# A two-layer vision transformer on eight cores: probabilities turned by matrix transposes, experts in 32-row column tiles, joint routing, moved warming calls

## The chip, the cores and the metric

One Trainium2 chip, all 8 cores. Each core computes 4 of the 32 images and holds all the weights it needs; the cores exchange nothing. The metric is the device time in microseconds of the slowest core, as the median of several runs.

## What is computed

A patch embedding (37 tokens with the class token, width 256), then two post-norm layers. Layer 0 has causal attention with 16 heads of 16 and a mixture of 8 experts of which each token takes two; layer 1 has causal attention with 16 heads of 64 and a feed-forward whose activations and weights are quantised. After each of the four parts comes a layer norm of `h + part(h)`.

```python
# attention (layer 1; layer 0 the same with heads of 16)
a = jnp.einsum('nhtd,nhsd->nhts', q, k) / math.sqrt(q.shape[3])
a = jnp.where(causal_forbidden[None, None], -jnp.inf, a)
a = jax.nn.softmax(a, axis=3)
y = jnp.einsum('nhts,nhsd->nthd', a, v).reshape(a.shape[0], t, -1)
# experts (layer 0)
logits = jnp.einsum('btd,ed->bte', x, Wr)
top_vals, top_idx = jax.lax.top_k(logits, K)          # K = 2 of E = 8
w = jax.nn.softmax(top_vals, axis=-1)
...
expert_out = jnp.einsum('becd,edf->becf', expert_in, We)   # at most C = 14 tokens each
out = jnp.einsum('btk,btkd->btd', w, gathered)
# feed-forward (layer 1)
g = bitlinear(x, w_gate); u = bitlinear(x, w_up)      # weights to -1, 0, 1; activations to 8 bits
h = jnp.square(jax.nn.relu(g)) * u
return bitlinear(h, w_down)
```

## The kernel before

Everything is written by hand for five engines, each with its own instruction list at the end of its function in `vit_tower`, and semaphores between them. There is no scheduler: an engine runs its list in order and stops at a wait until the semaphore is there. SyncE issues all loads at the start in one queue: patches with the embedding weights, constants, the layer 0 attention weights, `v1w`, the four parts of the experts' weights, then gate, the first half of `qk1w`, up, the second half, down, `o1w`.

The four images stand in two pairs (g = 0, 1), two images of a pair (a = 0, 1) on partitions 0 to 36 and 64 to 100, so that a tile has 101 rows (GT). The norms, the routing and the feed-forward go pair by pair. Attention goes in two halves of heads (b = 0, 1), each for all four images, in two PSUM banks. The table `FILLINGS` gives each result its bank or banks in the order in which they are filled; `claim` waits, on TensorE, for whoever drains what was there.

Softmax before. `masks` and `scores0` or `scores1` fill the scores of a half, rows being queries (kind `s0`, `s1`). VectorE takes the row maxima (`row_max`). TensorE computes the scores again with keys as rows (`st0`, `st1`), turns the small tile of maxima (`max_flip`), VectorE spreads it over the heads (`keep_nmax`), and TensorE subtracts it in the bank by a matrix product with ones (`less_max`). ScalarE's `exponentials` then write the turned probabilities `pt` directly from the bank, and `mix0` or `mix1` multiply them with the values. Layer 0 divides by the row sum after mixing (`normalise0`, the sum coming from a column of ones in `v0`). Layer 1 subtracts maximum and logarithm of the row sum: `less_rows`, `exp1`, `row_sum`, `log1`, `take_log` come ahead of its `max_flip`.

Experts before. Per pair, `choose_*` find the two best experts and `places` (a product with a triangle) the slot; `dispatch` gathers the tokens of all four images into 64-column groups, `experts` multiplies each group as stationary operand of 64 columns by the expert's 256 columns, two experts on the two halves of PSUM's partitions; `spread_flip` turns the gated places, and `combine` adds the results to the residual in `acc`. `sum_sizes(i)` on TensorE adds up what ScalarE's `size_sum(i, half)` summed of the three feed-forward weights, `ternary_mean`, `ternary_round` and `ternary_keep` quantise them; these fill gaps. `keep_warm(n, bank)` issues n products of ones by 512 columns whose result nobody reads. They stand ahead of `project0`, ahead of each `residual_moe`, and among the feed-forward's calls.

Matrix products in float32 appear as two records each in the trace (so 4 calls are 8 records), bf16 and fp32r ones and transposes as one. All matrix products have the line of the helper `mm`.

Of the kernel before, what the change touches and what calls it, by code (L numbers as in the profile page):

```python
# [44 lines left out]
WARM_Q = 6  # L45
HP = H // 2
SLOTS = E * CAP
TAKEN = 100.0
# [5 lines left out]
C_MASK, C_BEFORE = 128, 128 + 2 * S  # L54
C_PARITY = C_BEFORE + GT
C_PICK = C_PARITY + 4
C_IOTA = C_PICK + 8
# [13 lines left out]
    ("tok", 0, 0), ("tok", 1, 1), ("q0", 0, 2), ("k0", 0, 3), ("v0", 0, 4), ("s0", 0, 6, 7), ("s0", 1, 0, 1),  # L71
    ("st0", 0, 2, 3), ("st0", 1, 4, 5), ("y0", 0, 7), ("y0", 1, 1), ("o0", 0, 6), ("o0", 1, 0), ("t0", 0, 2), ("t0", 1, 3),
    ("h1t", 0, 4), ("h1t", 1, 5), ("logit", 0, 2), ("logit", 1, 3), ("acc", 0, 6), ("acc", 1, 0), ("place", 0, 7), ("place", 1, 1),
# [6 lines left out]
    ("down", 0, 5), ("down", 1, 0))  # L80
BANKS_OF = {f[0:2]: f[2:] for f in FILLINGS}
KINDS = list(dict.fromkeys(f[0] for f in FILLINGS)) + ["nt0", "nt1"]


def vit_tower(nc, consts, xw, qk0w, v0w, o0w, we, qk1w, v1w, o1w, wg, wu, wd, out):
    ctx = ExitStack()
    with ctx:
# [12 lines left out]
        mask_f = cst[0:GT, C_MASK:C_MASK + 2 * S]  # L100
        before_f = cst[0:GT, C_BEFORE:C_BEFORE + GT]
        parity, half_of = cst[:, C_PARITY:C_PARITY + 2], cst[:, C_PARITY + 2:C_PARITY + 4]
        pick_f = cst[:, C_PICK:C_PICK + 8]
# [8 lines left out]
        mask_b = sb("mask_b", [GT, 2, S], BF16)  # L112
# [43 lines left out]
        q0, q0_of = sb("q0", [128, KD, T]), sb("q0_of", [128, 2, KD, T])  # L156
# [115 lines left out]
        def nmax_ps(layer, b):  # L272
            return bank_of(f"s{layer}", b)[:, 300:300 + IMG * SLOT]

        def drained_when(kind, n):

            if kind in ("q0", "k0"):
                return drained[kind], 3
# [1206 lines left out]
```

## Time and profile before

| | us |
|---|---|
| median of 3 runs | 117.91 (116.45 to 118.08) |
| the profiled execution | 117.28 |
| its span on the slowest core (core 4) | 115.2 |
| spans of the eight cores | 110.3 to 115.2 |
| TensorE busy on core 4 | 92.6 (80%) |
| VectorE, ScalarE, GpSimd busy | 52.1, 45.7, 13.9 |

All times that follow are us from the start of the span on core 4 of the profiled execution. A row of the timeline is one instruction or several alike in one: its start, its duration, the engine, the line in the kernel, the operation, what it writes and reads, and in brackets how long the engine was idle before and what ended that. PE is TensorE, DVE VectorE, ACT ScalarE, POOL GpSimd. The granted clock of TensorE is given as a share of full speed.

### The profile page before, as it was taken

Reading aid. Unit: us, or ns where it says so; the run is one execution under the profiler, and the core shown is the slowest. Engines: PE = TensorE matmul, PEld = TensorE weight load, DVE = VectorE, ACT = ScalarE, POOL = GpSimd, SP = SyncE. Lnnn points to the kernel's source line nnn. Section 1 sums busy time; section 2 is a strip of 40 time slices with the busy share of each in tenths; the row PEclk is TensorE's granted clock in tenths of the full one; section 3 lists DMA queues with packets and bytes.
Section 4 is the critical chain, followed back from the end, with each engine's and each line's share of the span. In section 5 each row is a group of like instructions: output and inputs, shape, how many; then the busy total and the mean of one; then the engine's idle time right before and its main releaser. Section 6 shows DMA issues by size and latency. Waiting matters only on the chain.

```text
span 115.2 us, 2671 instructions; the slowest of 8 cores (110.3 to 115.2 us)
## 1 busy us (share of the span) xinstructions
PE 92.6 (80%) x1108; PEld 67.3 (58%) x1108; DVE 52.1 (45%) x151; ACT 45.7 (40%) x79; POOL 13.9 (12%) x41
## 2 busy tenths in 40 slices
PE   6958999778929969895898799889699765999800
PEld 6954986367525656573568689656447633444800
DVE  1004236654266056225109453393400188599971
ACT  5000452252315014953939919529702100765200
POOL 8700000000120000002303000000000035500040
PEclk9999999975595579999589999999859996799996
DMA  3899999999999700000000000000000000000002
GB/s 86 222 211 336 347 327 330 297 296 293 350 357 414 290 11 0 0 6 0 3 0 0 0 6 0 6 0 6 0 0 6 0 0 0 0 0 0 0 3 91
DMA packets 3691, 12.37 MB, mean 107 GB/s; under 512 B 352, under 2 KB 1504, under 8 KB 3040
## 3 DMA queue, kind: packets, MB, share of 16 engines
q1 hardware_dynamic: 3680, 12.21, 33.0%
q8 instruction: 8, 0.13, 0.5%
q14 instruction: 3, 0.02, 0.1%
HBM read 11.95 MB, written 0.26 MB: 106 GB/s over the span
## 4 chain that ended last, share of the span: by engine, by line
PE 53%; DVE 17%; ACT 11%; DMA 6%; issue 6%; POOL 1%; SPq 1%; POOLq 1%; DVEq 0%
PE psum L370 49%; DMA cst<-in_consts 6%; PE psum L380 3%; ACT ff_raw L876 3%; DVE nmax_t L1005 2%; SPq L345 1%; ACT space_xw L780 1%; DVE stats L1018 1%; ACT space_w L780 1%; ACT L838 1%; DVE hmax L1164 1%; DVE space_vo L1160 1%; DVE wq L1222 1%; POOL rstd L1342 1%; DVE h L1033 1%
## 5 line engine op out<-in xcount | busy, mean ns | idle before, releaser
L1342 POOL TENSOR_TENSOR rstd<-var_eps,mhalf 101x1 f32<-101x1 f32 x8 | 4.5, 561 | 81.8 <-DVE var_eps L1028 55.7
L370 PE MATMUL psum<-ones_b 128*128 128x512 bf16 x30 | 9.5, 445 | 0.0
L370 PE MATMUL psum<-space_vo,o1t 128*101 128x256 f32 x32 | 8.9, 433 | 0.8 <-DVE o1t L1060 0.8
L370 PE MATMUL psum<-space_xw 64*37 64x37 f32 (+1 forms) x280 | 7.3, 208 | 2.6 <-DMA space_xw<-in_xw 1.2
L370 PE MATMUL psum<-h2t,space_qk 128*128 128x148 f32 x64 | 8.6, 290 | 0.5 <-ACT h2t L780 0.5
L370 PEld LDWEIGHTS psum<-h2t,space_qk 128*128 128x128 f32 x64 | 8.1, 188 | 0.7 <-issue 0.7
L370 PEld LDWEIGHTS psum<-space_xw 64*37 64x37 f32 (+1 forms) x280 | 6.1, 118 | 4.3 <-DMA space_xw<-in_xw 1.5
L370 PEld LDWEIGHTS psum<-space_vo,o1t 128*101 128x101 f32 x32 | 5.8, 186 | 2.8 <-DVE o1t L1060 0.7
L876 ACT ACTIVATE ff_raw<-ff_raw,magic_t,winv 128x1024 f32<-128x1024 f32 x6 | 7.3, 1244 | 0.0
L801 ACT ACTIVATE pt<-psum 101x592 f32<-101x592 f32 x4 | 2.7, 678 | 10.0 <-PE psum L370 10.0
L870 ACT ACTIVATE wq<-ff_raw 128x1024 bf16<-128x1024 f32 x6 | 6.3, 1058 | 0.0
L370 PE MATMUL psum<-wq,xqt 128*101 128x512 bf16 x16 | 5.3, 489 | 0.8 <-issue 0.8
L1018 DVE BATCH_NORM_STATS2 stats<-psum 101x6 f32<-101x256 f32 x6 | 2.6, 428 | 6.9 <-PE psum L370 6.9
L370 PE MATMUL psum<-v1w_hi,h2t_hi 128*101 128x512 f32 x8 | 4.0, 503 | 1.5 <-POOL h2t_lo L1348 1.5
L1005 DVE TENSOR_TENSOR nmax_t<-psum,cst 64x592 f32<-64x592 f32 x4 | 3.1, 766 | 4.6 <-PE psum L475 4.6
L370 PEld LDWEIGHTS psum<-ones_b 128*128 128x128 bf16 x30 | 3.3, 114 | 2.9 <-issue 1.3
L983 DVE TENSOR_REDUCE nmax<-psum 101x16 f32<-101x592 f32 x4 | 3.0, 770 | 4.2 <-PE psum L370 4.2
L780 ACT ACTIVATE q<-psum 128x296 f32<-128x296 f32 x1 | 0.4, 417 | 10.6 <-PE psum L370 10.6
L370 PE MATMUL psum<-we_raw,xs 128*64 128x256 f32 x32 | 3.9, 384 | 0.8 <-issue 0.8
L370 PE MATMUL psum<-ones_b,few_ones 128*32 128x64 bf16 x72 | 3.6, 230 | 1.1 <-DVE ones_b L1227 1.1
L370 PEld LDWEIGHTS psum<-wq,xqt 128*101 128x101 bf16 x16 | 2.4, 164 | 3.3 <-issue 2.2
L880 ACT ACTIVATE space_qk<-psum 101x512 f32<-101x512 f32 x2 | 1.2, 597 | 8.0 <-PE psum L370 8.0
(170 smaller groups left out, 183.9 us busy)
## 6 DMA issues: line engine op xcount, KB each, us to landing
we_raw<-in_we SPq DMA_DIRECT2D x4, 512.0 KB, 12.1
space_qk<-in_qk1w SPq DMA_DIRECT2D x2, 1024.0 KB, 22.1
space_vo<-in_v1w SPq DMA_DIRECT2D x1, 1024.0 KB, 10.5
ff_raw<-in_wg SPq DMA_DIRECT2D x1, 1024.0 KB, 17.1
ff_raw<-in_wu SPq DMA_DIRECT2D x1, 1024.0 KB, 22.1
ff_raw<-in_wd SPq DMA_DIRECT2D x1, 1024.0 KB, 25.6
space_vo<-in_o1w SPq DMA_DIRECT2D x1, 1024.0 KB, 25.3
space_xw<-in_xw SPq DMA_DIRECT2D x2, 404.0 KB, 4.5
```

Of the source, the lines that this page charges most:

```text
L345: sp.dma_start(xw_t[:, c, :], xw[:, c, :]).then_inc(w_in[f"xw{i}"], 16)
L370: return nc.tensor.matmul(o, l, r, start=first, stop=last)
L380: last = nc.tensor.transpose(ps[0:size, i * step:i * step + GT], src[:, i * size:(i + 1) * size], (ident if id_ is None else id_)[0:GT, 0:GT])
L780: return nc.scalar.activation(o, i, ACT.Copy, scale=scale)
L801: nc.scalar.activation(pt[:, 2 * b:2 * b + 2, :, 0:S], half_banks(f"st{layer}", b), ACT.Exp).then_inc(drained[f"st{layer}"], 1)
L870: nc.scalar.activation(wq[:, i, c], ff_raw[i][:, c], ACT.Abs, accum_out=wabs[:, 2 * i + half:2 * i + half + 1]).then_inc(wabs_ready, 1)
L876: nc.scalar.activation(x, x, ACT.Identity, scale=winv[:, i:i + 1], bias=magic_t[:, :]).then_inc(wround, 1)
L880: nc.scalar.activation(relu[g][:, half, :], bank_of("gu", 4 * g + 2 * half)[0:GT, :], ACT.Relu).then_inc(relu_ready, 1)
L983: nc.vector.tensor_reduce(nmax_of(b), half_banks(f"s{layer}", b), AX.X, ALU.max, negate=True).then_inc(nmax_ready if layer else drained["s ...
L1005: nc.vector.tensor_tensor(nmax_t[b][:, :, :, :], x.unsqueeze(2).to_broadcast([64, IMG, 4 * PAIRS, S]), pick_f[0:64].unsqueeze(1).unsqueeze ...
L1018: nc.vector.bn_stats(stats[g][:, i, :], src).then_inc(ln_stats[i], 1)
L1342: nc.gpsimd.tensor_tensor(rstd[g][:, i:i + 1], var_eps[g][:, i:i + 1], mhalf[0:GT, :], ALU.pow).then_inc(ln_rstd[i], 1)
```

## The change

Softmax of both layers: the scores are computed once, with queries as rows. VectorE takes maxima and subtracts them into `p` (both layers), ScalarE takes the exponential in place. In layer 1 VectorE sums the rows, takes the reciprocal and multiplies (`share_rows`); no logarithm is taken. TensorE then turns `p` by transposes of 101 by 101, two heads' tiles of an image in each, eight per half (`p_flip`), ScalarE and VectorE copy four each out of PSUM (`keep_pt`), and mixing uses the copies. `q0_of`, the plain `k0`, `max_flip`, `less_max`, `keep_nmax` go. In layer 0 the value projection moves behind the scores, the second `keep_v0` to VectorE.

Experts: each pair has its own groups of 32 columns (28 used), four experts on the four quarters of PSUM's partitions, so `experts(g)` is 16 calls per pair; `spread_flip` and `combine` are two calls per pair instead of four. Choice, places, gates and slots are computed for both pairs at once.

Warming calls: six ahead of the first h1 turn, the first h2 turn and the first turn of the quantised activations; four ahead of the places; none ahead of the residuals.

The orders of ScalarE's and VectorE's lists change with it: both parts of `v1w_high` and `v1w_low`, the sums of the weights (`size_sum`, `sum_sizes`) and their rounding move later, and `h2t_low` goes from GpSimd to VectorE.

```diff
 WARM_Q = 6
+WARM_NORM = 6
+WARM_ROUTE = 4
 HP = H // 2
 SLOTS = E * CAP
+ROWS = IMG * CAP
+PLACES = 32
 TAKEN = 100.0
...
-            def less_max(layer, b):
-
-                pe.wait_ge(drained[f"nt{layer}"], b + 1)
-                for z in range(2):
-                    r = slice(32 * z, 32 * z + 32)
-                    for a in range(IMG):
-                        last = mm(tile_of(f"st{layer}", b, z, a, 0, 4 * PAIRS), ones[r, 0:S], nmax_t[b][r, a, :, :], False, True)
-                last.then_inc(full[f"st{layer}"], 1)
...
+            def p_flip(layer, b):
+
+                kind = f"pt{layer}"
+                claim(pe, kind, b)
+                if layer:
+                    pe.wait_ge(p_shared, b + 1)
+                else:
+                    pe.wait_ge(p_exp[0], b + 1)
+                pairs_of = p[b][:, :, :].rearrange("p (m y) s -> p m (y s)", y=2)
+                for m in range(8):
+                    last = nc.tensor.transpose(banks[BANKS_OF[kind, b][m // 4]][0:GT, m % 4 * GT:(m % 4 + 1) * GT], pairs_of[:, m, 0:GT],
+                                               ident[0:GT, 0:GT])
+                last.then_inc(full[kind], 1)
+
...
             def h1_flip(g):
                 ps = claim(pe, "h1t", g)
+                if g == 0:
+                    keep_warm(WARM_NORM, ps)
                 pe.wait_ge(h1_ready, g + 1)
                 flip(ps, h1[g], KD).then_inc(full["h1t"], 1)
...
+            def places():
+
+                ps = claim(pe, "place")
+                keep_warm(WARM_ROUTE, ps)
+                pe.wait_ge(chosen_ready, 1)
+                mm(ps[0:GT, 0:PAIRS * E], before_b[:, :], chosen[:, :, :].rearrange("p g e -> p (g e)")).then_inc(full["place"], 1)
+
...
-            def experts(n):
-
-                ps = claim(pe, "ye", n)
-                if n == 0:
-                    pe.wait_ge(drained["xs"], IMAGES)
-                for u in (2 * n, 2 * n + 1):
-                    pe.wait_ge(w_in[f"we{u}"], 16)
+                pe.wait_ge(spread_ready, IMG)
+                flip(ps, spread[:, g, :, :].rearrange("p e x -> p (e x)"), 2).then_inc(full["gt"], 1)
+
+            def experts(g):
+
+                ps = claim(pe, "ye", g)
+                if g == 0:
+                    pe.wait_ge(drained["xs"], 2)
+                for u in range(2):
                     for k in range(KD):
-                        for z in range(2):
-                            last = mm(ps[64 * z:64 * z + 64, u % 2 * D:(u % 2 + 1) * D], xs[:, k, 2 * u + z, :],
-                                      we_t[:, u, k, z * D:(z + 1) * D], k == 0, k == KD - 1)
+                        for z in range(4):
+                            e = 4 * u + z
+                            if g == 0:
+                                pe.wait_ge(w_in[f"we{e // 2}"], 16)
+                            last = mm(ps[PLACES * z:PLACES * z + PLACES, u * D:(u + 1) * D], xs[:, g, k, e, :],
+                                      we_t[:, e // 2, k, e % 2 * D:(e % 2 + 1) * D], k == 0, k == KD - 1)
                 last.then_inc(full["ye"], 1)
...
+            mix0(1, 1)
             out0_flip(0)
             out0_flip(1)
             out0(0)
@@ -711,64 +726,57 @@
             h1_flip(1)
             route(0)
             route(1)
-            residual_moe(0, 4)
-            residual_moe(1, 4)
-            places(0)
-            places(1)
+            residual_moe(0)
+            residual_moe(1)
+            places()
             dispatch()
             experts(0)
+            experts(1)
             spread_flip(0)
             spread_flip(1)
-            experts(1)
             sum_sizes(0)
             combine(0)
             combine(1)
-            sum_sizes(1)
             h2_flip(0)
             values1(0, 0)
             values1(0, 1)
-            sum_sizes(2)
             h2_flip(1)
             for f in range(4):
                 project1(f)
-            masks(1, 0, 0)
-            scores1(0, 0)
-            masks(1, 0, 1)
-            scores1(0, 1)
+            masks(1, 0)
+            scores1(0)
+            sum_sizes(1)
             for f in range(4, 8):
                 project1(f)
-            masks(1, 1, 0)
-            scores1(1, 0)
-            max_flip(1, 0)
-            masks(1, 1, 1)
-            scores1(1, 1)
-            less_max(1, 0)
+            masks(1, 1)
+            scores1(1)
+            p_flip(1, 0)
             values1(1, 0)
             values1(1, 1)
             mix1(0)
             residual1(0)
-            max_flip(1, 1)
+            residual1(1)
+            p_flip(1, 1)
+            sum_sizes(2)
             out1(0, 0, 4)
-            less_max(1, 1)
-            residual1(1)
             out1(1, 0, 4)
             mix1(1)
             out1(0, 4, KO)
             out1(1, 4, KO)
+            xr_flip(0)
...
@@ -895,57 +892,53 @@
             nc.scalar.activation(spare[:, :], ones[:, 0:1], ACT.Exp)
             act.wait_ge(tables_ready, 6)
             keep_q0()
-            keep_q0_of(0)
-            keep_q0_of(1)
+            exponentials(0, 0)
             keep_v0(0)
-            keep_v0(1)
-            v1w_high(0)
-            exponentials(0, 0)
             exponentials(0, 1)
-            v1w_high(1)
+            keep_pt(0, 0)
+            keep_pt(0, 1)
             keep_o0t(0)
             keep_o0t(1)
-            size_sum(0, 0)
+            v1w_high(0)
             keep_h1t(0)
             keep_h1t(1)
-            size_sum(0, 1)
-            gap_exp(0)
-            gap_exp(1)
-            keep_xs(0)
-            size_sum(1, 0)
+            gap_exp()
+            v1w_high(1)
+            keep_xs()
+            size_sum(0, 0)
+            keep_ys()
             keep_spread(0)
             keep_spread(1)
-            keep_ys(0)
-            size_sum(1, 1)
...
             def row_max(layer, b):
                 dve.wait_ge(full[f"s{layer}"], b + 1)
-                nc.vector.tensor_reduce(nmax_of(b), half_banks(f"s{layer}", b), AX.X, ALU.max,
-                                        negate=True).then_inc(nmax_ready if layer else drained["s0"], 1)
-
-            def less_rows(b):
-
-                dve.wait_ge(nmax_ready, b + 1)
-                nc.vector.tensor_tensor(p1[b][:, :, :, :], half_banks("s1", b), nmax_of(b).unsqueeze(3).to_broadcast([GT, 2, 4 * PAIRS, S]),
-                                        ALU.add).then_inc(drained["s1"], 1)
-
-            def row_sum(b):
-                dve.wait_ge(p1_exp, b + 1)
-                nc.vector.tensor_reduce(psum1[b][:, :, :], p1[b][:, :, :, :], AX.X, ALU.add).then_inc(psum1_ready, 1)
-
...
+            def keep_pt(layer, b):
+                dve.wait_ge(full[f"pt{layer}"], b + 1)
+                nc.vector.tensor_copy(pt_of(b, 1), pt_ps(layer, b, 1)).then_inc(pt_odd[layer], 1)
+
+            def share_rows(b):
+
+                dve.wait_ge(p_exp[1], b + 1)
+                nc.vector.tensor_reduce(psums[b][:, :], p[b][:, :, 0:S], AX.X, ALU.add).then_inc(psums_ready, 1)
+                dve.wait_ge(psums_ready, b + 1)
+                nc.vector.reciprocal(pshare[b][:, :], psums[b][:, :]).then_inc(pshare_ready, 1)
+                dve.wait_ge(pshare_ready, b + 1)
+                nc.vector.tensor_tensor(p[b][:, :, 0:S], p[b][:, :, 0:S], pshare[b][:, :].unsqueeze(2).to_broadcast([GT, 16, S]),
+                                        ALU.mult).then_inc(p_shared, 1)
 
...
+            keep_ys()
             ternary_mean(0)
             ternary_inverse(0)
             norm1_front(0)
             norm1_back(0)
             norm1_front(1)
+            h2t_low(0)
+            norm1_back(1)
+            h2t_low(1)
+            ternary_keep(0)
+            row_max(1, 0)
+            share_rows(0)
             ternary_mean(1)
             ternary_inverse(1)
-            norm1_back(1)
+            row_max(1, 1)
+            share_rows(1)
+            keep_pt(1, 0)
+            gu_sizes()
+            keep_o1t(0)
+            keep_pt(1, 1)
             ternary_mean(2)
             ternary_inverse(2)
-            ternary_keep(0)
-            gu_sizes()
             ternary_keep(1)
-            row_max(1, 0)
-            less_rows(0)
-            row_sum(0)
-            take_log(0)
-            keep_nmax(1, 0)
             ternary_keep(2)
-            row_max(1, 1)
-            less_rows(1)
-            row_sum(1)
-            take_log(1)
-            keep_o1t(0)
-            keep_nmax(1, 1)
             keep_o1t(1)
             norm2_stats(0)
```

The first place is TensorE's list in layer 0, from the projections of q and k to the output projection. `space_w` holds the layer 0 weights, `k_of,q` are scores, `q_of,k` the turned ones, `cst,nmax` and `cst,p` turns against the identity, `v,pt` is mixing. Before:

```order
L370 MATMUL psum<-space_w,h0t 64x128 x16
L370 MATMUL psum<-mask_b,ident_b 101x296 x4
L370 MATMUL psum<-k_of,q 37x74 x32
L370 MATMUL psum<-mask_b,ident_b 101x296 x2
L370 MATMUL psum<-q_of,k 37x74 x16
L370 MATMUL psum<-mask_b,ident_b 101x296 x2
L370 MATMUL psum<-q_of,k 37x74 x16
L475 MATMUL psum<-cst,nmax 128x101
L370 MATMUL psum<-cst,h0t 101x128 x2
L370 MATMUL psum<-nmax_t,ones 37x296 x4
...
L370 MATMUL psum<-v,pt 64x34 x32
L380 MATMUL psum<-cst,o_0 128x101 x2
```

And in the changed kernel:

```order
L383 MATMUL psum<-mask_b,ident_b 101x296 x4
L383 MATMUL psum<-k_of,q 37x74 x32
L383 MATMUL psum<-space_w,h0t 64x128 x16
L488 MATMUL psum<-cst,p 101x101 x8
L383 MATMUL psum<-cst,h0t 101x128 x2
L488 MATMUL psum<-cst,p 101x101 x8
L383 MATMUL psum<-cst,h0t 101x128 x2
L383 MATMUL psum<-v,pt 64x34 x32
L393 MATMUL psum<-cst,o_0 128x101 x2
```

The turned scores and the two turned subtractions are gone, two blocks of eight turns have come, and the values stand behind the scores.

The second place is ScalarE's list around the experts: `wq,wabs<-ff_raw` is `size_sum` (gate's halves wait for `in_gate`), `ff_raw<-ff_raw,magic_t,winv` is `ternary_round`, `xs` the gathered tokens, `ys` the experts' results. Before:

```order
L870 ACTIVATE wq,wabs<-ff_raw 128x1024 [waits in_gate]
L780 ACTIVATE h1t<-psum 128x202 [waits full_h1t] x2
L870 ACTIVATE wq,wabs<-ff_raw 128x1024 [waits in_gate]
L864 ACTIVATE egap<-gap 101x1 [waits gap_ready] x2
L780 ACTIVATE xs<-psum 128x16x14 [waits rest_ready,full_xs]
L780 ACTIVATE xs<-psum 128x16x14
L870 ACTIVATE wq,wabs<-ff_raw 128x1024 [waits in_up]
L780 ACTIVATE spread_t<-psum 128x404 [waits full_gt] x2
L780 ACTIVATE ys<-psum 128x512 [waits full_ye]
L870 ACTIVATE wq,wabs<-ff_raw 128x1024 [waits in_up]
L870 ACTIVATE wq,wabs<-ff_raw 128x1024 [waits in_down] x2
```

And in the changed kernel:

```order
L788 ACTIVATE v1w_hi<-space_vo 128x1024 [waits in_v1]
L788 ACTIVATE xs<-psum 128x32x14 [waits rest_ready,full_xs]
L867 ACTIVATE wq,wabs<-ff_raw 128x1024 [waits in_gate]
L788 ACTIVATE ys<-psum 128x512 [waits full_ye]
L788 ACTIVATE spread_t<-psum 128x202 [waits full_gt] x2
L867 ACTIVATE wq,wabs<-ff_raw 128x1024 [waits in_gate]
L867 ACTIVATE wq,wabs<-ff_raw 128x1024 [waits in_up]
L873 ACTIVATE ff_raw<-ff_raw,magic_t,winv 128x1024 [waits winv_ready]
L788 ACTIVATE h2t<-psum 128x2x101 [waits full_h2t]
```

The second half of gate's sum stood ahead of `xs`; now it stands behind `spread_t`.

The third place is VectorE's list in layer 1's softmax, from the second half's maxima to the last copy ahead of the norm. Before:

```order
L983 TENSOR_REDUCE nmax<-psum 101x2x8
L989 TENSOR_TENSOR p_1<-psum,nmax 101x592
L994 TENSOR_REDUCE psum_1<-p_1 101x16
L999 TENSOR_TENSOR nmax<-nmax,lse_1 101x2x8
L1060 COPY o1t<-psum 128x2x4x37
L1005 TENSOR_TENSOR nmax_t<-psum,cst 64x592
L1060 COPY o1t<-psum 128x2x4x37
```

And in the changed kernel:

```order
L976 TENSOR_REDUCE nmax<-psum 101x16
L978 TENSOR_TENSOR p<-psum,nmax 101x16x37
L988 TENSOR_REDUCE psums<-p 101x16
L990 RECIPROCAL pshare<-psums 101x16
L992 TENSOR_TENSOR p<-p,pshare 101x16x37
L983 COPY pt<-psum 101x4x101
...
L1050 COPY o1t<-psum 128x8x37
L983 COPY pt<-psum 101x4x101
...
L1210 TENSOR_SCALAR wq<-ff_raw 128x2048
L1212 TENSOR_SCALAR wq<-wq 128x2048
...
L1050 COPY o1t<-psum 128x8x37
```

The first copy of turned probabilities (`pt`) stands behind all five operations of the second half, and the rounded weights of up and down (two such pairs of instructions, of which one is shown) are clipped between the two copies of `o1t`.

## Rows read from the trace of the kernel before

**Rows 1.** Spans and mean granted TensorE clock of the slowest and the fastest core.
```profile
core 4: 115.2 us, clock 0.888
core 5: 110.3 us, clock 0.931
```

**Rows 2.** The page: chain that ended last, and clock and DMA in 40 slices.
```profile
PEclk9999999975595579999589999999859996799996
DMA  3899999999999700000000000000000000000002
...
PE 53%; DVE 17%; ACT 11%; DMA 6%; issue 6%; POOL 1%; SPq 1%; POOLq 1%; DVEq 0%
```

**Rows 3.** Windows: length, busy (count) of PE, PEld, DVE, ACT, POOL; clock, DMA.
```profile
31.65:33.30 1.65, 0.00 (x1) 0.03 (x1) 1.27 (x4) 0.00 (x0) 0.69 (x2) 1.00 0.93 330
53.84:55.29 1.45, 0.00 (x0) 0.03 (x1) 0.48 (x4) 1.43 (x3) 0.72 (x2) 0.97 0.01 6
```

**Rows 4.** Timeline of TensorE's matrix products.
```profile
9.46 1.46 PE L370 MATMUL psum<-ones_b 128*128 128x512 bf16 x6
...
16.20 1.09 PE L370 MATMUL psum<-k_of,q 32*37 32x74 f32 x64
...
22.93 0.66 PE L370 MATMUL psum<-v,pt 101*64 101x34 f32 x16
...
25.03 1.93 PE L370 MATMUL psum<-v,pt 101*64 101x34 f32 x32 [0.57 <-issue]
...
43.46 1.95 PE L370 MATMUL psum<-we_raw,xs 128*64 128x256 f32 x16 [0.83 <-issue]
45.34 0.91 PE L380 MATMUL psum<-cst,spread 101*128 101x101 f32 x8
...
49.02 3.67 PE L370 MATMUL psum<-ys,spread_t 128*101 128x256 f32 x16 [0.35 <-DVE ys L1056]
...
60.91 4.26 PE L370 MATMUL psum<-h2t,space_qk 128*128 128x148 f32 x32 [0.52 <-ACT h2t L780]
...
79.11 1.14 PE L370 MATMUL psum<-pt,space_w 37*64 37x37 f32 x64
...
90.28 3.70 PE L370 MATMUL psum<-space_vo,o1t 128*101 128x256 f32 x16 [0.59 <-DVE o1t L1060]
...
96.60 3.37 PE L370 MATMUL psum<-wq,xqt 128*101 128x512 bf16 x8 [0.75 <-issue]
```

**Rows 5.** Weight loads of the experts, from the groups by shape (busy, mean ns).
```profile
L370 PEld LDWEIGHTS psum<-we_raw,xs 128*64 128x64 f32 x32 | 2.3, 136 | 1.8 <-issue 1.0
```

**Rows 6.** Timeline of VectorE.
```profile
13.77 0.96 DVE L972 TENSOR_SCALAR k_of<-psum,cst 128x296 f32<-128x296 f32 x2 [2.34 <-PE psum L370]
...
17.07 1.46 DVE L983 TENSOR_REDUCE nmax<-psum 101x16 f32<-101x592 f32 x2 [1.97 <-PE psum L370]
...
33.46 0.54 DVE L1033 TENSOR_SCALAR h<-psum,mv,rstd 101x256 f32<-101x256 f32 x1 [0.31 <-POOL rstd L1342]
...
41.04 0.46 DVE L1103 TENSOR_TENSOR slot_of<-psum,cst 101x112 f32<-101x112 f32 x2 [3.34 <-PE psum L370]
...
67.79 0.77 DVE L989 TENSOR_TENSOR p<-psum,nmax 101x592 f32<-101x592 f32 x1
...
74.56 1.21 DVE L1222 TENSOR_SCALAR wq<-ff_raw 128x2048 bf16<-128x2048 f32 x1
75.80 0.69 DVE L1224 TENSOR_SCALAR wq<-wq 128x2048 bf16<-128x2048 bf16 x1
...
106.45 0.49 DVE L1177 TENSOR_SCALAR space_vo<-space_vo,hscale 101x512 f32<-101x512 f32 x1
```

**Rows 7.** Timeline of ScalarE.
```profile
49.29 1.06 ACT L870 ACTIVATE wq<-ff_raw 128x1024 bf16<-128x1024 f32 x1
...
68.60 0.70 ACT L834 ACTIVATE p<-p 101x592 f32<-101x592 f32 x1 [2.52 <-DVE p L989]
...
69.74 1.28 ACT L838 ACT_TABLE_LOAD   x1
```

More of the change, by code:

```diff
@@ L432, in tile_of, with masks @@
                 return psum[side(a), BANKS_OF[kind, b][z], x * S:(x + n) * S].rearrange("p (x s) -> p x s", s=S)
-            def masks(layer, b, turned):
-                kind = f"st{layer}" if turned else f"s{layer}"
+            def masks(layer, b):
+                kind = f"s{layer}"
                 claim(pe, kind, b)
@@ L448, in scores0, with scores1 @@
                         for t in range(KD):
-                            own, of = (k0, q0_of) if turned else (q0, k0_of)
-                            last = mm(tile_of(kind, b, z, t, 2 * i, 2), own[r, t, image(0, i)], of[r, :, t, image(0, i)], False,
-                                      not turned and i == IMAGES - 1)
-                if not turned:
-                    last.then_inc(full[kind], 1)
-            def scores1(b, turned):
-                kind = "st1" if turned else "s1"
-                if not turned:
-                    pe.wait_ge(drained["qk1"], 4 * b + 4)
-                for g in range(PAIRS):
+                            last = mm(tile_of("s0", b, z, t, 2 * i, 2), q0[r, t, image(0, i)], k0_of[r, :, t, image(0, i)], False, i == IMAGES - 1)
+                last.then_inc(full["s0"], 1)
+            def scores1(b):
+                pe.wait_ge(drained["qk1"], 4 * b + 4)
+                for n in range(IMAGES):
                     for i in range(4):
@@ L463, in scores1 @@
                             r = slice(64 * z, 64 * z + 64)
-                            for a in range(IMG):
-                                q, k = q1[r, 4 * b + i, image(g, a)], k1[r, 4 * b + i, image(g, a)]
-                                l, m = (k, q) if turned else (q, k)
-                                last = mm(tile_of(kind, b, z, a, 4 * g + i, 1), l, m.unsqueeze(1), False, not turned and (g, i) == (PAIRS - 1, 3))
-                if not turned:
-                    last.then_inc(full[kind], 1)
@@ L569, in combine @@
                 pe.wait_ge(drained["gt"], g + 1)
-                pe.wait_ge(drained["ye"], 2)
-                for u in range(E // 2):
-                    last = mm(bank_of("acc", g)[0:GT, 0:D], spread_t[g][:, u, :], ys[:, u, :], False, u == E // 2 - 1)
+                pe.wait_ge(ys_ready[g], 1)
+                for u in range(2):
+                    last = mm(bank_of("acc", g)[0:GT, 0:D], spread_t[g][:, u, :], ys[g][:, u, :], False, u == 1)
                 last.then_inc(full["acc"], 1)
-            def places(g):
-                ps = claim(pe, "place", g)
-                pe.wait_ge(chosen_ready, g + 1)
-                mm(ps[0:GT, 0:E], before_b[:, :], chosen[g][:, :]).then_inc(full["place"], 1)
             def h2_flip(g):
                 ps = claim(pe, "h2t", g)
+                if g == 0:
+                    keep_warm(WARM_NORM, ps)
                 pe.wait_ge(h2_ready, g + 1)
@@ new lines, in slots, with spread_gates @@
+            def slots():
+                dve.wait_ge(full["place"], 1)
+                place = bank_of("place")[0:GT, 0:PAIRS * E].rearrange("p (g e) -> p g e", g=PAIRS)
+                nc.vector.tensor_tensor(slot_of[:, :, :, :], place.unsqueeze(3).to_broadcast([GT, PAIRS, E, CAP]),
+                                        place_of.unsqueeze(1).unsqueeze(1).to_broadcast([GT, PAIRS, E, CAP]), ALU.is_equal).then_inc(drained["place"], 1)
+            def spread_gates():
+                dve.wait_ge(gate2_ready, 1)
+                dve.wait_ge(drained["place"], 1)
+                dve.wait_ge(rest_ready, 1)
```

453 lines of the change are left out of this document (210 added, 243 removed), and 13 rows, old and new, of the table FILLINGS.

## The prediction

> **What bounds the kernel now.** First the spans of the cores [rows 1]. The profiled execution took 117.28 us, its slowest core (core 4) 115.2 us; 2.1 us lie around it, and it stands 0.6 us under the median of the three runs, 117.91. The mean granted clock of TensorE there is 0.888. It has two levels, 2.4 GHz (1.00) and 1.2 GHz (0.50), so the low level held for (1 - 0.888) x 2 x 115.2 = 25.8 us. Core 5 has 0.931 and 110.3 us, thus 15.2 us low. Between the two, 10.6 us of low clock go with 4.9 us of span: 0.46 us for each. A low clock doubles TensorE's work, and a small part of that hides in waits.
>
> Then the page [rows 2]. Of the chain that ended last 53% is TensorE, 17% VectorE, 11% ScalarE. Transfers fill the first 40 us, but only the constants stand in the chain. So two things count: the work in the chain, and where the clock is low. The slices show low stretches of about 6 us at 25 and at 35, and shorter ones near 55, 82 and 96. Two windows [rows 3] show what came ahead of a fall: TensorE sat idle from 31.65 to 33.30 and from 53.84 to 55.29, waiting for a norm and for the values' operand, and the clock fell within 2 us.
>
> **The change, stage by stage.** I take core 4's times, first as if the clock stayed at 1.00, then the clock apart. The weights' transfers keep their order; everything that uses the late ones still starts after 40, except the experts, whose parts are issued before the gate weights.
>
> *Layer 0 scores and softmax.* The two scaled copies of q, the plain k, the turned scores and the subtraction of turned maxima go; the value projection moves behind the scores. Scores started at 16.20 [rows 4]; now they need only both copies of k, which end at 13.77 + 0.96 = 14.73 [rows 6]: 14.75. The maxima started 0.87 after them (17.07), so at 15.6. Per half VectorE now takes a maximum (0.73) and a subtraction (0.77 as in layer 1, [rows 6]): 17.15 and 18.7. Exponentials of 0.70 [rows 7] end at 17.9 and 19.45. Eight turns cost 0.91 [rows 4], a copy of 404 columns 404/592 of 0.77, thus 0.53. The second half's turns end at 20.4, residual0 (four records of 128 columns, 0.5) at 20.9; then 64 mixing records, 16 in 0.66 [rows 4]: 23.55. Before, mixing ended at 25.03 + 1.93 = 26.96. Of the 3.4 us gained 0.6 are clock (its last 32 records took 1.93 instead of 1.32).
>
> *Output, norm, routing.* A 256-column record costs 0.229 (16 in 3.67, [rows 4]). Before, out0's eight at half clock, 3.67, ended at 31.65 [rows 3], so dividing and turning took 1.0. Now 23.55 + 1.0 + 1.83 = 26.4. The norm ended 2.35 later (33.46 + 0.54, [rows 6]), now 28.75. The six new warming calls (1.46, [rows 4]) lie in the 1.65 us that TensorE idled there, and cost nothing at full clock, 1.25 at half. Turning, logits and the joint choice (one chain, but only after both logits) give chosen at 31.5. Before, TensorE came late, through eight warming calls at half clock. Now it reaches the places at 32.1, its four calls (1.0) included: slot_of starts at 32.35 instead of 41.04 [rows 6]. From there to the experts it was 2.42; I keep 2.5: 34.85 instead of 43.46.
>
> *Experts.* Before: 32 records with 64 columns of weights, 16 in 1.95, 0.122 each [rows 4], against 0.229 for full width: two halves side by side, 1.9 times as fast. Now 64 records with 32 columns of weights. If four run side by side, 0.06 each and 3.9 us again; if only two, 7.8; if none, 64 x 0.229 = 14.7. I take 3.9, as the halves overlapped almost fully: done at 38.8. The Trainium skill, "TensorE: Matmul & The Clock Gate", Part 3, "Measured speedup vs the span model", gives four small tiles 3.07 times the speed of one; by that the experts would take 4.8 us. The turns of spread halve (0.45 for 0.91), the combination too (1.83 for 3.67).
>
> *Weight sums.* Here the order adds a wait. ScalarE now sums the gate weights' second half behind keep_spread. The turns end at 39.25, keep_spread at 39.75, the sum (1.06 and a short read, [rows 7]) at 41.0. sum_sizes(0) on TensorE waits for it, with both combinations, the warming calls and the h2 turn queued behind. Combination starts at 41.5, not 39.75; before, 49.02: the gain drops from 8.6 to 7.5.
>
> *Norm and layer 1 projections.* First combination and norm (0.9 + 2.35), turn and operand copies (1.8): values start at 46.65 for 55.29 [rows 3]. Twelve 512-column records cost 2.9 (0.24 each, as the warming ones); sum_sizes(2) no longer follows. Turn and copy again: projections start at 50.35 for 60.91 [rows 4]. They take twice 4.26 as before, and one pass of scores between them (1.2) with its masks goes: layer 1's second scores end at 62.2.
>
> *Layer 1 softmax.* Both logarithms, four table loads (1.28 each, [rows 7]), the flips and the subtraction go. In their place, per half, VectorE takes maximum, subtraction, sum, reciprocal and product (4 x 0.77 + 0.2, [rows 6]), and TensorE turns. Following VectorE: second maximum 62.3, subtraction until 63.85, exponential 64.6, product 66.4. Only behind it stands keep_pt(1,0), which the first mixing needs: 66.95. TensorE has the values done at 65.95 and waits 1.05: the new wait. Mixing starts at 67.0 for 79.11 [rows 4]. Then residuals 0.9, turns 0.9, a sum 0.4, out1's first sixteen records 3.67, mixing 1.14: 75.3. ternary_keep(2) (1.21 + 0.69, [rows 6]) leaves VectorE at 75.5, just in time for keep_o1t(1). The last out1 starts at 76.1 for 90.28 [rows 4].
>
> *Tail.* Unchanged but for six warming calls in the wait ahead of the first turn. Gate and up start at 82.4 for 96.60. Their 3.37 us at half clock become 1.9; of the 1.5 gained 1.0 reaches the end, as VectorE takes over: round_h at 91.2 for 106.45 [rows 6]. The rest, 8.75 us, stays: span 100.
>
> **The clock.** A span of 100 needs full clock. Idle stretches remain: parts of 23.6 to 24.7, 39.25 to 41.0, 45 to 46.6, 65.95 to 67, some as long as the one before the fall at 55. I expect two short low stretches and a longer one on the slowest core, about 13 us for 25.8. At 0.46 that is 6 us: span 106, and with 2.1 around it 108.1.
>
> **Rivals.**
> 1. *The clock falls as often as before.* For: mixing with 34 columns hardly loads TensorE, the waits at 39 and 66 are new, and both idle windows of [rows 3] were followed by a fall. Against: warming calls fill the three longest gaps. Then 25 us low, 11.5 on 100, and 2.1: 113, with some of it hidden.
> 2. *The warming calls hold it nearly throughout.* 4 us low: 100 + 2 + 2.1, about 104.
> 3. *The 32-row tiles do not overlap: slower.* At 0.229 a record the experts take 10.8 us more: 108.1 + 10.8 = 118.9, above the 117.9 of before. It decides from 0.21 us a record on. Two side by side give 112. For: twice as many weight loads, each 0.136 at 64 columns [rows 5]. Against: those loads hid, since a record with its load of 0.136 came every 0.122. The Trainium skill, same page and part, "What overlaps and what doesn't", says that a weight load overlaps a running matmul only where the row group differs, and these tiles share all rows; by that each of the 64 would stand after the record ahead. The trace of before disagrees with it, by the same 0.122.
> 4. *VectorE becomes the bound in layer 1*, with h2t_low and keep_pt on it too. Each us that its ops cost more between 51 and 66 delays keep_pt(1,0); its five ops of 0.77 could cost 0.2 more in their strided form, at both halves: 2 us, 110.
>
> **How the numbers follow.** Forecast, with one to four falls (105.5 to 110.5): 0.58. Rival 1: 0.15. Rival 2: 0.12. Rival 3: two side by side 0.08, none 0.03. Rival 4: 0.04. The range 103.5 to 113 takes in the forecast, most of rivals 1 and 2, and 4; about 0.15 lie outside. A measurement of this kernel tells 2% from no change. Faster than 115.55 needs only that the experts overlap and that most of the stage gains stand: 0.93; within 2%: 0.05; slower: 0.02.
>
> **What would show it.** Scores at 14.8 and mixing from 21; slot_of at 32 to 34 (37 or more: the clock fell as before); expert records 0.06 apart (0.12 or 0.23: rival 3); TensorE idle before sum_sizes(0), and again before layer 1's first mixing behind keep_pt on VectorE; one table load in all; 8 to 18 us of low clock on the slowest core. Wrong it would be if rows of layer 1 do not carry over to the new shapes, or if the clock falls where no wait hides it.

## The result and the profile after

| | before | after |
|---|---|---|
| median, us | 117.91 (116.45 to 118.99, 6 runs) | 107.66 (107.13 to 108.42, 6 runs) |
| profiled execution, us | 117.28 | 108.42 |
| spans of the cores | 110.3 to 115.2 | 102.4 to 106.5 |

The ratio is 0.9158, 95% interval 0.908 to 0.9235: 8.4% less time. The forecast was 108.1. In some executions the cores of one half of the chip lag at a lower clock; a ratio with an interval is taken without them where that can be done, a median with them. The cores' spans and clocks (view of [rows 1]), with the slowest, core 5, among them:

```profile
core 1: 102.4 us, clock 0.970
...
core 4: 105.4 us, clock 0.938
core 5: 106.5 us, clock 0.939
core 6: 102.7 us, clock 0.972
```

Core 5 was at the low level for (1 - 0.939) x 2 x 106.5 = 13.0 us, where core 4 had 25.8 before. The page after, for [rows 2]; the last row is the chain that ended last:

```profile
PEclk9999999997699999999999999997559999999995
DMA  2989999999999985000000000000000000000002
...
PE 46%; DVE 25%; DMA 8%; ACT 8%; issue 7%; SPq 2%; POOL 1%; POOLq 1%; DVEq 0%
```

VectorE's share of the chain rose from 17 to 25%. Two low stretches are left, near 27 and near 76 (a slice is 2.66 us), besides the last slice, which was low before too. TensorE's timeline of core 4, for [rows 4]; the numbers of after are of this core unless another is named:

```profile
14.75 1.08 PE L383 MATMUL psum<-k_of,q 32*37 32x74 f32 x64 [0.62 <-DVE k_of L965]
...
20.86 2.06 PE L383 MATMUL psum<-v,pt 101*64 101x34 f32 x64
...
24.28 3.51 PE L383 MATMUL psum<-space_w,o0t 128*101 128x256 f32 x8
...
36.00 3.66 PE L383 MATMUL psum<-we_raw,xs 128*32 128x256 f32 x64 [0.77 <-issue]
39.59 0.57 PE L393 MATMUL psum<-cst,spread 101*128 101x101 f32 x4
41.77 0.58 PE L383 MATMUL psum<-wabs,ones 128*128 128x1 f32 x4 [1.61 <-ACT wq L867]
42.20 1.95 PE L383 MATMUL psum<-ys,spread_t 128*101 128x256 f32 x8
...
50.94 4.29 PE L383 MATMUL psum<-h2t,space_qk 128*128 128x148 f32 x32 [0.52 <-ACT h2t L788]
...
56.93 2.26 PE L383 MATMUL psum<-h2t,space_qk 128*128 128x148 f32 x16
60.93 2.29 PE L383 MATMUL psum<-h2t,space_qk 128*128 128x148 f32 x16 [1.74 <-DVE wmean L1194]
...
63.73 0.80 PE L383 MATMUL psum<-space_xw 64*37 64x37 f32 x64 [0.25 <-ACT space_xw L788]
...
69.55 1.16 PE L383 MATMUL psum<-pt,space_w 37*64 37x37 f32 x64 [1.35 <-DVE pt L983]
...
73.44 6.27 PE L383 MATMUL psum<-space_vo,o1t 128*101 128x256 f32 x16
...
81.40 3.70 PE L383 MATMUL psum<-space_vo,o1t 128*101 128x256 f32 x16 [0.60 <-DVE o1t L1050]
...
87.88 1.90 PE L383 MATMUL psum<-wq,xqt 128*101 128x512 bf16 x8 [0.97 <-DVE xqt L1143]
```

Against the landmarks of the prediction, which are of full clock:

| start of | before | predicted | after | late by |
|---|---|---|---|---|
| layer 0 scores | 16.20 | 14.75 | 14.75 | 0 |
| output of layer 0 (out0) | | 24.55 | 24.28 | -0.3 |
| `slot_of` | 41.04 | 32.35 | 33.55 | 1.2 |
| experts | 43.46 | 34.85 | 36.00 | 1.15 |
| combination | 49.02 | 41.5 | 42.20 | 0.7 |
| layer 1 projections | 60.91 | 50.35 | 50.94 | 0.6 |
| layer 1 second scores (predicted end 62.2, less 0.80) | | 61.4 | 63.73 | 2.3 |
| layer 1 first mixing | 79.11 | 67.0 | 69.55 | 2.55 |
| last out1 | 90.28 | 76.1 | 81.40 | 5.3 |
| gate and up | 96.60 | 82.4 | 87.88 | 5.5 |

Read downward, the last column tells where time went that the stages did not hold: 1.5 us in out0, mostly at half clock (3.51 for 1.95 on cores whose clock held there); 1.7 between the projections and the second scores; 2.6 in out1's first sixteen records, largely at half clock (6.27 for 3.70). All four table loads around the logarithms are gone; one, at 0.72, is left.

Core 4 is one pattern of several. Where the clock fell in this execution, by rows that took longer: in out0 on cores 0, 1, 4, 5 and 6, in the experts on cores 3 and 7 (5.81 and 5.76 us for 3.66), in out1 on cores 0, 2, 4 and 5.

### The profile page after: what moved, and what is told of

It reads as the page before. It is cut to its first block, busy times and chain, and to the rows that moved or that the text cites. A ratio compares the mean times of both kernels' runs of the same rounds, so it can differ in the third digit from the quotient of the medians.

```text
span 106.5 us, 2304 instructions; the slowest of 8 cores (102.4 to 106.5 us)
## 1 busy us (share of the span) xinstructions
PE 83.6 (79%) x937; PEld 63.2 (59%) x937; DVE 53.8 (50%) x144; ACT 39.5 (37%) x70; POOL 12.4 (12%) x37
## 4 chain that ended last, share of the span: by engine, by line
PE 46%; DVE 25%; DMA 8%; ACT 8%; issue 7%; SPq 2%; POOL 1%; POOLq 1%; DVEq 0%
PE psum L383 40%; DMA cst<-in_consts 8%; PE psum L488 3%; PE psum L393 3%; DVE hmax L1152 2%; DVE p L978 2%; DVE nmax L976 2%; ACT p L803 2%; DVE stats L1004 2%; SPq L358 2%; DVE psums L988 1%; DVE p L992 1%; ACT space_qk L881 1%; DVE space_vo L1148 1%; POOL rstd L1322 1%
## 5 line engine op out<-in xcount | busy, mean ns | idle before, releaser
L383 PE MATMUL psum<-ones_b 128*128 128x512 bf16 x44 | 11.1, 379 | 0.0
L383 PE MATMUL psum<-space_vo,o1t 128*101 128x256 f32 x32 | 9.9, 478 | 0.6 <-DVE o1t L1050 0.6
L383 PE MATMUL psum<-space_xw 64*37 64x37 f32 (+1 forms) x152 | 5.7, 216 | 1.8 <-DMA space_xw<-in_xw 1.2
L383 PEld LDWEIGHTS psum<-space_xw 64*37 64x37 f32 (+1 forms) x152 | 4.6, 124 | 3.1 <-DMA space_xw<-in_xw 1.9
L803 ACT ACTIVATE p<-p 101x592 f32<-101x592 f32 x4 | 2.9, 713 | 6.1 <-DVE p L978 6.1
L788 ACT ACTIVATE space_xw<-psum 128x296 f32<-128x296 f32 x8 | 3.3, 413 | 3.8 <-PE psum L383 3.7
L383 PE MATMUL psum<-wq,xqt 128*101 128x512 bf16 x16 | 3.8, 380 | 1.1 <-DVE xqt L1143 1.0
L488 PE MATMUL psum<-cst,p 101*101 101x101 f32 x32 | 4.1, 279 | 0.5 <-ACT p L803 0.4
L383 PEld LDWEIGHTS psum<-ones_b,few_ones 128*32 128x32 bf16 x72 | 3.8, 130 | 1.1 <-DVE ones_b L1215 1.1
L383 PE MATMUL psum<-we_raw,xs 128*32 128x256 f32 x64 | 3.7, 380 | 0.8 <-issue 0.8
## 6 DMA issues: line engine op xcount, KB each, us to landing
ff_raw<-in_wg SPq DMA_DIRECT2D x1, 1024.0 KB, 16.8
```

The source lines that it names most:

```text
L383: return nc.tensor.matmul(o, l, r, start=first, stop=last)
L488: last = nc.tensor.transpose(banks[BANKS_OF[kind, b][m // 4]][0:GT, m % 4 * GT:(m % 4 + 1) * GT], pairs_of[:, m, 0:GT], ident[0:GT, 0:GT])
L788: return nc.scalar.activation(o, i, ACT.Copy, scale=scale)
L803: nc.scalar.activation(p[b][:, :, 0:S], p[b][:, :, 0:S], ACT.Exp).then_inc(p_exp[layer], 1)
```

## The experiments

A word on how they are weighed. Of each kernel the time is the median of all its executions, the ratio stands against the kernel before on the same chip. That kernel took 117.91 beside the changed one, 118.59 beside the first four experiments (without new calls, before with calls moved, gate sum, mean) and 117.47 beside the other four, so a difference between medians of two series can be off by 0.4 to 1.1 us. For every core of every execution the low time is (1 - clock) x 2 x span. A straight line through span against low time gives the span at full clock and what one low us costs. For the kernel after (48 points) that is 99.8 us and 0.46; for the kernel before (176 points) 106.5 us and 0.34. The full-clock value of before lies outside its points, whose shortest span is 109.0, and is an estimate.

**Warming calls apart from the structure.** Two kernels: after without its twenty-two new calls, and before with only the calls moved (six ahead of each first turn, four ahead of the first places, none ahead of the residuals). Nothing reads what these calls compute.

```diff
-WARM_NORM = 6
-WARM_ROUTE = 4
+WARM_NORM = 0
+WARM_ROUTE = 0
```

> The changed kernel without its four new groups of warming calls (three of six, one of four); those ahead of the layer 0 projections and in the feed-forward stay. Theory A (the low clock made up about half of the gain, and the warming calls took it away): the slowest core has 20 to 26 us of low clock instead of 13, and 0.46 us of span for each of them gives 111 to 113 us instead of 107.7; slot_of starts at 35 or later instead of 33.6. Theory B (the list without the turned scores is itself dense enough, the calls only fill waits): 107 to 108.5 us, clock near 0.94.

```diff
# in the kernel before; the same in h2_flip and xr_flip, and keep_warm(4, ps) in places
                 ps = claim(pe, "h1t", g)
+                if g == 0:
+                    keep_warm(6, ps)
...
-            residual_moe(0, 4)
-            residual_moe(1, 4)
+            residual_moe(0, 0)
+            residual_moe(1, 0)
```

> The kernel before with only the warming calls moved: six ahead of the first h1 turn, the first h2 turn and the first turn of the quantised activations, four ahead of the first places, none ahead of the two residuals. Theory A: the low clock falls from about 25 to 14 us on the slowest core, places are reached at 38 to 39 instead of 40.8, and the time is 113 to 115 us. Theory B: 117 to 118 us, since the falls at 25 and at 34.8 come from the waits of the old softmax, and the calls run at half clock.

| | median | mean low us | low us of the slowest core | span at full clock |
|---|---|---|---|---|
| before (chip of the next two) | 118.59 | 20.6 | 25.5 | 106.5 |
| before, calls moved | 112.18, ratio 0.9465 (0.936 to 0.9571) | 10.1 | 16.4 | 106.2 |
| after, no new calls | 113.53 (112.81 to 114.74) | 20.7 | 28.2 | 99.8 |
| after | 107.66 | 8.5 | 12.8 | 99.8 |

(Low times and full-clock spans of before are over both chips; the slowest core's low time is the mean over the executions.) The first kernel's time came out 0.5 us above its theory A, but one sign of that theory missed: `slot_of` started at 31.6 to 33.2 on all eight cores, not at 35 or later, since the clock fell only behind it. The second came out below its theory A, with the first places at 36.9 on its slowest core. The two parts of the change add up, within the uncertainty of the series. The calls halve the low time in either structure or do better, leave the span at full clock, and are worth 6.4 and 5.9 us of the median. The rest takes 6.4 to 6.7 us from the span at full clock, hardly touches the mean low time, and is worth 5.1 and 4.5 us of the median. No run takes the new softmax and the new experts apart. Where the calls act the cores show: without them the experts lost clock on all eight cores (5.19 to 6.50 us), with them on two; gate and up on five (3.32 to 3.57 us for 1.90), with them on none. Without the calls the wait for the first norm is bare again. TensorE of core 7, the one whose clock fell least there:

```profile
25.14 1.94 PE L383 MATMUL psum<-space_w,o0t 128*101 128x256 f32 x8
28.76 0.36 PE L393 MATMUL psum<-cst,h 101*128 101x101 f32 x2 [1.68 <-DVE h L1019]
...
33.26 2.05 PE L383 MATMUL psum<-slot_of,h 37*128 37x112 f32 x16 [0.57 <-DVE slot_of L1092]
36.08 5.20 PE L383 MATMUL psum<-we_raw,xs 128*32 128x256 f32 x64 [0.76 <-issue]
```

Dispatch then takes 2.05 instead of 1.15 and the experts 5.20 instead of 3.66; on core 4 of the same execution they took 6.50. Idle time ahead of a fall is the pattern of [rows 3], though there the clock fell within 2 us of it and here only some 3 us behind it.

**The pause before the seventh projection.** `project1(6)` claims bank 0, which `sum_sizes(1)` filled; it is free when VectorE has read it in `ternary_mean(1)`, and that stands behind `share_rows(0)`. VectorE of after:

```profile
57.39 0.78 DVE L978 TENSOR_TENSOR p<-psum,nmax 101x592 f32<-101x592 f32 x1
58.94 0.77 DVE L988 TENSOR_REDUCE psums<-p 101x16 f32<-101x592 f32 x1 [0.78 <-ACT p L803]
59.74 0.25 DVE L990 RECIPROCAL pshare<-psums 101x16 f32<-101x16 f32 x1
60.03 0.78 DVE L992 TENSOR_TENSOR p<-p,pshare 101x592 f32<-101x592 f32 x1
60.72 0.15 DVE L1194 TENSOR_SCALAR wmean<-psum 128x1 f32<-128x1 f32 x1
```

The sum was in the bank by 57.1 (its products end then). VectorE could have read it at 58.2, while it idled for the exponential. Moved there:

```diff
             row_max(1, 0)
-            share_rows(0)
             ternary_mean(1)
             ternary_inverse(1)
+            share_rows(0)
```

> The changed kernel with ternary_mean(1) and ternary_inverse(1) ahead of share_rows(0) on VectorE, where it waits 0.78 us for the exponential anyway. Theory: TensorE's 1.74 us ahead of project1(6), which waits for the bank that wsum 1 holds, vanish, layer 1's second scores start at 62 instead of 63.7, and the time is 105.9 us. Rival: VectorE and ScalarE, not TensorE, set layer 1's mixing, and the wait there grows from 1.35 to 3 us: 107.5.

Median 106.81, ratio 0.893 (0.8839 to 0.902), 0.85 under after, on a chip where the kernel before took 0.7 more, and 0.9 above what was expected. The slowest core had 15.3 us of low clock on average, for 12.8 in after, which takes back part of the gain. The sixteen records of each half of the projections now run as one row without a pause, and the next wait stands (core 1):

```profile
55.15 4.29 PE L383 MATMUL psum<-h2t,space_qk 128*128 128x148 f32 x32
...
65.78 1.16 PE L383 MATMUL psum<-pt,space_w 37*64 37x37 f32 x64 [1.35 <-DVE pt L983]
```

**The wait before layer 1's first mixing**, which the prediction had seen: `keep_pt(1, 0)` behind `share_rows(1)` on VectorE.

```diff
             row_max(1, 1)
-            share_rows(1)
             keep_pt(1, 0)
+            share_rows(1)
```

> The changed kernel with keep_pt(1, 0) ahead of share_rows(1) on VectorE, in the 0.78 us that it waits for the exponential. Theory: TensorE's wait of 1.35 us ahead of layer 1's first mixing vanishes, mixing starts at 68.2 instead of 69.55, and the time is 106.3 us. Rival: what is gained is lost at p_flip(1, 1) or at the last copy of o1t, which VectorE and ScalarE cannot give earlier: 107.5.

Median 105.29, ratio 0.8967 (0.8887 to 0.9046), 2.4 under after and 1.0 better than expected. Mixing follows at once, and out1 keeps its clock (core 5 shown, and so on all eight):

```profile
66.73 1.16 PE L383 MATMUL psum<-pt,space_w 37*64 37x37 f32 x64
...
69.87 3.68 PE L383 MATMUL psum<-space_vo,o1t 128*101 128x256 f32 x16
```

The mean low time is 4.6 us for 8.5. The wait cost its 1.35 us, and on some cores a fall of the clock behind it besides. One profiled execution of each kernel shows it: where this wait stands (after, and the runs on warming calls, gate sum, mean, order and values), 20 of 48 cores lost clock in out1's first sixteen records, 7 of the 16 measured on the chip of this run among them; where it is gone (this run and all three moves), none of 16. Falls in out0 and in the experts stay.

**The wait for the gate weights' sum.** Here too the prediction had seen the wait.

```diff
             size_sum(0, 0)
+            size_sum(0, 1)
             keep_ys()
             keep_spread(0)
             keep_spread(1)
-            size_sum(0, 1)
```

> The changed kernel with size_sum(0, 1) right behind size_sum(0, 0) on ScalarE. Theory: TensorE's 1.61 us ahead of sum_sizes(0) vanish, the combination starts at 40.6 instead of 42.2, and all that follows moves with it: 106.1 us. Rival: the start is given back within the norm or because the clock now falls elsewhere: 107 us or more. keep_ys and keep_spread may come 0.1 us later.

Median 108.42, ratio 0.9165 (0.9076 to 0.9255), where 106.1 was expected: no gain in the time, as its rival had it. The wait is gone (core 4):

```profile
34.77 3.66 PE L383 MATMUL psum<-we_raw,xs 128*32 128x256 f32 x64 [0.77 <-issue]
38.77 0.53 PE L383 MATMUL psum<-wabs,ones 128*128 128x1 f32 x4
39.19 1.97 PE L383 MATMUL psum<-ys,spread_t 128*101 128x256 f32 x8
```

This core has a span of 99.2 us, and six of the eight lie at 99.2 to 100.5. But two took 104, with clocks of 0.932 and 0.948, and the metric is the slowest. On core 6 the experts lost clock (5.35), and out1 too (5.38). Over the eight executions of this kernel the mean low time, 8.3 us, is that of after. But that is the mean over all cores. The slowest core of each execution had 16.8 us low on average, for 12.8 in after; at 0.45 that is 1.8 us, all that the wait gave. Why the slowest cores fell further here is not settled, and so it stays open what this move alone is worth in the median.

**All three moves.**

> The three moves together (gate's sum, the mean, the first copy of turned probabilities). Theory: the three waits (1.61, 1.74, 1.35) all stand in TensorE's list one behind the other, so 4.7 us go: 103.0 us, 0.957 of the changed kernel. Rival: the rounding and clipping of up and down (ScalarE, VectorE) becomes the bound ahead of the last copy of o1t, 104.5 to 105.

Median 101.28 (99.4 to 103.02), 101.28 / 117.47 = 0.862 by the medians; the ratio of 0.8514 (0.8432 to 0.8596) rests on two executions, 99.4 and 99.72. It is the fastest version, 6.4 us under after and 1.7 better than expected; its slowest execution is faster than the fastest of after (107.13). Its mean low time is 4.1 us, its span at full clock 95.2. Where each move acts, on one core of each kernel (after: core 5, gate sum: 4, mean: 1, `pt`: 5, all three: 5):

| from, to | after | gate sum | mean | `pt` | all three |
|---|---|---|---|---|---|
| layer 0 scores to layer 1 projections | 36.16 | 32.84 | 34.60 | 34.62 | 32.83 |
| projections to first mixing | 18.62 | 18.62 | 16.62 | 17.19 | 15.20 |

In the first row 1.5 of after's 36.16 is the half clock of out0, so the gate sum is worth 1.8. In the second the mean is worth 2.0 and `pt` 1.4, and together they give 3.4. Each wait stood on the path, and taking one away did not bring out another in its place: from the first mixing to the end these cores need 32.4 to 32.6 us in the four changed versions, as core 1 of after does (102.4 - 70.00 = 32.4). The slowest core of the profiled execution, 4 with 101.1 us, is slow for another reason too: it had its patches late, and its scores started at 18.84.

**Order within the experts.** Do the four tiles run together only since their four loads stand next to each other?

```diff
-                    for k in range(KD):
-                        for z in range(4):
+                    for z in range(4):
+                        for k in range(KD):
```

> The changed kernel with the loops over k and z in experts exchanged, so that the two products of one column tile follow each other and the next tile comes only then. All computed as before. Theory A (products overlap only with neighbours on another column tile): the 64 records take 5.5 to 7.5 us instead of 3.66, the time is 109.5 to 111.5. Theory B (each tile's products queue by themselves and the tiles run on whatever the order): 3.7 us, 107.7.

Median 107.76 (106.26 to 108.19), as after, and as theory B has it. On core 4:

```profile
33.93 3.71 PE L383 MATMUL psum<-we_raw,xs 128*32 128x256 f32 x64 [0.77 <-issue]
```

The order does not matter: a tile's two products one behind the other still overlap with those of the other tiles.

**The value projection ahead of the scores**, as before the change:

```diff
             project0("k0", D)
+            values0()
             pe.wait_ge(tables_ready, 6)
...
             scores0(1)
-            values0()
```

(with `("v0", 0, 0)` ahead of the `s0` in `FILLINGS`).

> The changed kernel with the value projection back ahead of the masks and scores of layer 0. Theory: scores start at 16.3 instead of 14.75, and nothing covers VectorE's maxima and subtractions, so mixing starts 1.5 us later: 109.2 us. Rival: the scores wait for k_of anyway and TensorE catches up: 107.7 to 108.

Median 111.34, ratio 0.9531 (0.946 to 0.9602): 3.7 us slower than after (3.6 than the run before this one, on the same chip), over twice the expected price of 1.5. Core 5, the slowest:

```profile
16.74 1.08 PE L383 MATMUL psum<-k_of,q 32*37 32x74 f32 x64
20.07 0.93 PE L488 MATMUL psum<-cst,p 101*101 101x101 f32 x8 [2.25 <-ACT p L803]
...
24.01 3.63 PE L383 MATMUL psum<-v,pt 101*64 101x34 f32 x64
```

TensorE idles 2.25 us for the first exponential, and the clock falls: mixing takes 3.63 us for 2.06. The span at full clock rose by 1.6, the mean low time from 8.5 to 15.8. The values' 1.97 us between scores and turns are work and warming in one.

## Why the prediction was right, and which step missed

*Layer 0 scores to out0.* Held within 0.3 us. The mixing was 0.6 cheaper than worked out: 64 records in 2.06, 0.032 each, while the row of 16 in 0.66 holds a fixed part that the step multiplied by four. Dividing and turning took 1.4 for 1.0, so the two misses partly cancel.

*Experts.* Held: 64 records in 3.66 us, 0.057 each, against 3.9 predicted. Rival 3 is false. Against the 0.229 of a full-width record that is four times the speed. The Trainium skill, "TensorE: Matmul & The Clock Gate", Part 3, "Measured speedup vs the span model", has 3.07 for four row tiles and 2.38 for three column tiles. The prediction took the first for these column tiles; 14.7 / 3.07 = 4.8 us is an estimate from it, and the trace, with 3.66, is faster. Nor does the trace agree with the rule of the same part, "What overlaps and what doesn't", that a weight load overlaps a running matmul only where the row group differs: the 64 loads share all rows, take 0.110 each, 7.0 us together, and yet records and loads are through in 3.66.

*Weight sums.* The wait was foreseen at 1.75 us and measured 1.61; its worth, 1.8, is shown on the path, but not in the median.

*The step that missed: layer 1 projections.* It read "They take twice 4.26 as before, and one pass of scores between them (1.2) with its masks goes". They take twice 4.29, but with a pause of 1.74 us in the second half, worth 2.0. The prediction followed VectorE through the second half's softmax only. The first half's gained a sum, a reciprocal and a product, and `ternary_mean(1)` was queued behind them, with the bank that `project1(6)` claims. It is kin to rival 4, in that VectorE holds up TensorE, but not by dearer operations (0.78 us for 0.77): by what stands behind them. Moving the mean shows it. It means that the new softmax, four table loads lighter, gained nothing up to the first mixing: from the projections to it core 4 took 18.20 us before and 18.62 after. Without the two waits core 5 takes 15.20.

*The wait before mixing.* Foreseen at 1.05, measured 1.35 (in part by the reciprocal, 0.25 for 0.2, and the copy, 0.57 for 0.53). Foreseen too was that it matters; not that it takes the clock with it.

*The clock.* The amount held: 13.0 us on the slowest core for "about 13", and 0.46 us of span for each. The places held in part. The prediction named the waits at 24, 39, 45 and 66. The falls in out0 came right behind the first, though three cores with the same wait kept their clock; those in out1 came behind the last, and for out1 the runs show that without the wait they stay away. None came behind the waits at 39 and 45. The falls in the experts of cores 3 and 7 it did not name: the waits ahead of them, 0.57 and 0.76, are those of core 4, whose clock held there. That is its own sign of being wrong, a fall where no wait hides it, on two cores of eight. The slope of 0.46, drawn from two cores of one execution before, is that of the kernel after; over 176 points before it is 0.34. So the split behind the forecast was off in its first part: 115.2 - 0.46 x 25.8 = 103.3 at full clock before, hence 3.3 us from the structure and 5.9 from the clock; the runs give 4.5 to 5.1 of the median (6.4 to 6.7 of the span at full clock) and 5.9 to 6.4. The total did not rest on it, but on the sum of 100 and the low time.

*The sum at full clock.* The fall in out0 cost core 4 1.5 us. The later one cost more than out1's 2.6, as it began ahead of out1: from the first mixing to the second core 4 took 79.64 - 69.55 = 10.09, core 1, whose clock held there, 6.74:

```profile
70.00 1.16 PE L383 MATMUL psum<-pt,space_w 37*64 37x37 f32 x64 [1.35 <-DVE pt L983]
...
76.74 1.16 PE L383 MATMUL psum<-pt,space_w 37*64 37x37 f32 x64
```

Core 4's own span less both is 105.4 - 1.5 - 3.35 = 100.5, half a microsecond above the sum of 100; the line over all cores gives 99.8, and the shortest of the 48 spans was 99.9. That closeness is partly luck. Less 1.5, the late times of the table are -0.8 at the combination, 0.8 at the second scores and 1.05 at the first mixing; less both falls, 0.45 at the last out1. So the pause, about 1.7, and the longer wait, 0.3, were made up for by stages that came out cheaper than worked out: some 0.8 up to the combination and 0.6 between the first mixing and the last out1.

*Tail.* Gate and up came 6.48 behind the last out1 (6.3 predicted) and took 1.90 us, as foreseen, now waiting 0.97 for `keep_xqt(0)` on VectorE. From there to the last rescaling (L1165) it was 8.5 us on core 5, 8.8 predicted.

## What to carry to other kernels

Where an operation is added to an engine's list, go through everything queued behind it, down to the shortest reads, and ask whose bank they hold: here one of 0.15 us held TensorE for 1.74. A short wait of TensorE can cost more than its length where the clock is at stake, as the one ahead of the first mixing did, so independent work or warming calls belong into such waits, and the price of a wait is best taken with and without them. With a metric of the slowest core, separate the span at full clock from the low time over all cores and executions, and look at the low time of each execution's slowest core, not only at the mean; one profile shows where one core's clock fell, not where they fall.

## What was not expected of the hardware

- Four tiles of 32 columns run at 0.057 us a record, four times the full-width rate, with all loads hidden, whichever of the two loops is outside (3.66 and 3.71 us).
- The clock can fall in the experts with no longer wait ahead of it than on cores where it holds. In after they took 5.81 us on core 3 and 3.66 on core 4, with 0.57 and 0.76 us of waiting ahead of dispatch and experts on the one, 0.58 and 0.77 on the other. In the version with all three moves they took 5.35 us on core 4 and 3.66 on core 5, again with the same waits (core 4, which in this execution had started late):

```profile
36.60 1.15 PE L383 MATMUL psum<-slot_of,h 37*128 37x112 f32 x16 [0.57 <-DVE slot_of L1092]
38.51 5.35 PE L383 MATMUL psum<-we_raw,xs 128*32 128x256 f32 x64 [0.76 <-issue]
```

- The same code with the same waits falls on some cores and not on others. In after, cores 1 and 6 have 0.970 and 0.972 where the rest have 0.938 to 0.951. What decides between them stays open; whether the small products ahead of the experts play a part was not tested.
